# Attention by pairs of steps, with projection units in halves and a reordered front, in a fused AdaLN, attention and expert layer

**Trace summary.** The page is one execution under the profiler, slowest core; times in us unless marked ns, Lnnn a source line. Parts: engine busy times, 40 slices in busy tenths (PEclk is TensorE's granted clock), DMA queues, the critical chain, the costliest instruction groups (busy, mean ns, idle before and its releaser), DMA issues.

```text
span 1531.5 us, 23814 instructions; the slowest of 8 cores (1509.1 to 1531.5 us)
## 1 busy us (share of the span) xinstructions
PE 1381.4 (90%) x8080; PEld 718.9 (47%) x8080; DVE 586.0 (38%) x974; ACT 539.5 (35%) x799; POOL 388.4 (25%) x540
## 2 busy tenths in 40 slices
PE   3298999999999888499989999999999999999996
PEld 2144333333332244244537548557567576476453
DVE  6555465667443378123122223132232232232222
ACT  0365678787777846110211102202201111111010
POOL 2254111212121246620222121220221121212131
PEclk9999999999999999799989999999999999999998
DMA  9999144433342498997969968977978988889683
GB/s 277 236 161 114 55 107 102 134 102 110 56 70 63 75 268 284 154 155 154 162 124 185 152 150 172 165 157 165 169 162 169 184 159 154 176 166 154 141 290 109
DMA packets 67426, 235.08 MB, mean 153 GB/s; under 512 B 12000, under 2 KB 12016, under 8 KB 66928
## 3 DMA queue, kind: packets, MB, share of 16 engines
q0 software_dynamic: 43088, 155.25, 56.7%
q1 hardware_dynamic: 19616, 65.73, 13.3%
q10 hardware_dynamic: 4608, 12.58, 2.6%
HBM read 327.88 MB, written 46.19 MB: 244 GB/s over the span
## 4 chain that ended last, share of the span: by engine, by line
PE 76%; DMA 10%; ACT 4%; issue 3%; DVE 3%; POOL 1%; another core or an unknown queue 1%; ACTq 0%; SPq 0%; DVEq 0%; POOLq 0%
PE S L697 35%; PE ut L750 10%; PE z L750 8%; PE ut L506 7%; PE S L565 5%; PE z L589 5%; PE S L524 3%; PE z L594 3%; DMA wf<-wmod 3%; DMA xw<-x 3%; ACT PT L885 2%; DMA y<-XR,il_s 1%; DMA wqk<-wqk 1%; DMA ring<-wrt 1%
## 5 line engine op out<-in xcount | busy, mean ns | idle before, releaser
L931 ACT ACTIVATE sil<-S 128x384 f32<-128x384 f32 (+2 forms) x240 | 109.3, 456 | 701.5 <-PE S L697 685.7
L697 PE MATMUL S<-XgT,ring 128*128 128x384 bf16 x2048 | 337.2, 328 | 6.7 <-DVE act L1227 4.8
L1227 DVE TENSOR_TENSOR act<-sil,S 128x384 bf16<-128x384 f32 (+2 forms) x240 | 122.2, 510 | 432.1 <-PE S L697 404.9
L697 PEld LDWEIGHTS S<-XgT,ring 128*128 128x128 bf16 x2048 | 201.1, 98 | 141.1 <-issue 10.8
L697 PE MATMUL S<-Hb,shw 128*128 128x256 bf16 (+1 forms) x1792 | 229.3, 290 | 13.9 <-DVE act L1227 13.8
L885 ACT ACTIVATE PT<-S 128x1024 bf16<-128x1024 f32 x224 | 212.4, 1029 | 41.5 <-PE S L565 41.1
L697 PEld LDWEIGHTS S<-Hb,shw 128*128 128x128 bf16 x1792 | 175.6, 98 | 67.4 <-issue 21.5
L320 POOL DMA_DIRECT2D ring<-wrt x168 | 90.0, 538 | 414.4 <-PE S L697 341.3
L1342 POOL TENSOR_SCALAR_AFFINE_SELECT PT<-PT 128x256 bf16<-128x256 bf16 x128 | 69.1, 549 | 255.6 <-ACT PT L885 204.2
L565 PE MATMUL S<-Qb,Kb 64*128 64x512 bf16 (+3 forms) x640 | 114.5, 352 | 14.7 <-ACT PT L885 12.2
L506 PE MATMUL ut<-Hb,wqk 128*128 128x512 bf16 x512 | 120.2, 379 | 2.2 <-DMA wqk<-wqk 2.2
(11 more groups left out here) (114 smaller groups left out, 1293.0 us busy)
## 6 DMA issues: line engine op xcount, KB each, us to landing
ring<-wrt POOLq DMA_DIRECT2D x168, 512.0 KB, 12.8
wm<-wmod SPq DMA_DIRECT2D x32, 512.0 KB, 5.0
wbf<-wrt POOLq DMA_DIRECT2D x24, 512.0 KB, 9.6
shw<-wsh POOLq DMA_DIRECT2D x24, 512.0 KB, 11.6
ring<-wbf POOLq DMA_DIRECT2D x24, 512.0 KB, 6.9
wf<-wmod SPq DMA_DIRECT2D x16, 512.0 KB, 11.3
xt<-x ACTq DMA_DIRECT2D x16, 512.0 KB, 21.8
xw<-x SPq DMA_DIRECT2D x16, 512.0 KB, 5.8
```

The source lines that it names most:

```text
L697: mm = e.matmul(out, w[:, m * 1024 + dc * 128: m * 1024 + (dc + 1) * 128], rhs, start=(dc == 0), stop=(dc == DC - 1), skip_group_check=True)
L931: e.activation(sil[q % 2][:, 0:n], S2[q % 2][:, 0:n], AF.Silu).then_inc(a_sl, 1)
L1227: e.tensor_mul(act[:, a0 + ic * n:a0 + (ic + 1) * n], sil[q % 2][:, 0:n], S2[q % 2][:, 512:512 + n]).then_inc(v_act, 1)
```

**Old kernel.**

| what | value |
|---|---|
| median of 3 runs | 1529.32 us |
| the profiled execution's own time | 1533.06 us |
| its span on the slowest core (core 5) | 1531.5 us |
| spans of the 8 cores | 1509.1 to 1531.5 us |
| TensorE matmul busy (PE) | 1381.4 us, 90% |
| VectorE (DVE) / ScalarE (ACT) / GpSimd (POOL) busy | 38% / 35% / 25% |
| first transpose of the front | 67.44 us |
| first scores of attention | 163.01 us |
| first matmul of the output projection | 534.8 us |

**Computes.**

```python
mod = (silu(c) @ wmod).reshape(B, 6, 1, -1)
sa, ca, ga, sb, cb, gb = (mod[:, i] for i in range(6))
ga, gb = (sign(g) * maximum(abs(g), 0.25) for g in (ga, gb))
h = layernorm(x) * (1 + ca) + sa
k, q, v = h @ W_K, h @ W_Q, h @ W_V            # 16 heads of 64
attn = softmax(causal(q @ k.T) / sqrt(64))     # 2048 x 2048, per head
x = x + ga * ((attn @ v) @ W_O)
h = layernorm(x) * (1 + cb) + sb
id, score = argmax(h @ gate_w), sigmoid(max(h @ gate_w))
routed = swiglu_expert[id](h * score)          # 8 experts, 1024 -> 2048 -> 1024
x = x + gb * (swiglu_shared(h) + routed)
```

**Change tried.** The scores of two steps are issued together, then the values of two steps, then half a unit (4 of its 8 matmuls) after 16 of the 20 pairs of each head pair. Four of the eight units of head pair 0 leave the front for the attention loop, so each unit now comes closer to its use, and the last head pair carries eight halves. VectorE's copies of the units and its side work are reordered. In the front, ScalarE builds the diagonals, the loads of x are issued in between, the statistics and the scaling of tile 0 come earlier, GpSimd asks for the V weights after the thirteenth instead of the eighth modulation block, and TensorE waits for them in four parts. In the expert stage the scaling of gathered rows for expert 2 comes behind another group.

```diff
-FILL = (3, 7, 11, 17, 23, 29, 35, 39)
+HALVES = (0, 1, 2, 3, 4, 5, 7, 8, 10, 11, 13, 14, 15, 16, 17, 18)
...
# sync
+                e.wait_ge(a_nx, 8)
                 load_wm(16)
                 load_wm(17)
...
# tensor
-                def unit(u):
+                def half_unit(hu):
+                    u, half = hu // 2, hu % 2
...
-                    for dc in range(DC):
+                    for dc in range(4 * half, 4 * half + 4):
...
-                    mm.then_inc(p_u, 1)
+                    if half:
+                        mm.then_inc(p_u, 1)
...
-                    if t and t % 4 == 0:
-                        unit(2 * (t // 4 - 1))
-                        unit(2 * (t // 4 - 1) + 1)
+                    if t in (4, 8):
+                        for hu in range(t - 4, t):
+                            half_unit(hu)
                 project_v(NB - 1)
-                unit(6)
-                unit(7)
...
-                nu = 8
-                for i in range(NST + 1):
-                    if i + 2 < NST:
-                        scores(i + 2)
-                    if i:
-                        values(i - 1)
-                        if (i - 1) % NPAIR in FILL and nu < 8 * FC:
-                            unit(nu)
-                            nu += 1
+                nh = 8
+                for j in range(NST // 2):
+                    if 2 * j + 2 < NST:
+                        scores(2 * j + 2)
+                        scores(2 * j + 3)
+                    values(2 * j)
+                    values(2 * j + 1)
+                    if j % (NPAIR // 2) in HALVES and nh < 16 * FC:
+                        half_unit(nh)
+                        nh += 1
...
# scalar
+                for n in range(2 * DC):
+                    e.wait_ge(v_mod, n + 1)
...
+                    e.activation(diag[n % 2][:], identb[:], AF.Identity,
+                                 scale=modc[:, n:n + 1]).then_inc(a_dg, 1)
+                    if n in (5, 7, 10, 11):
+                        load_x((5, 7, 10, 11).index(n))
...
+                    if n == 13:
+                        spread_of(0)
+                        normal(0, xt[0][:])
...
# vector, in each head pair
                 for fc in range(FC):
                     g = fc * NTC
-                    u = 8 * (fc + 1)
+                    u = 8 * fc + 4
...
                     keep_z(g)
-                    if more:
-                        keep_unit(u)
+                    keep_unit(u)
                     if fc:
                         scale_z(g - 1)
-                    side_work(g)
-                    if more:
-                        keep_unit(u + 1)
+                    keep_unit(u + 1)
                     scale_z(g)
                     keep_z(g + 1)
-                    if more:
-                        keep_unit(u + 2)
-                    side_work(g + 1)
-                    if more:
-                        keep_unit(u + 3)
+                    keep_unit(u + 2)
+                    side_work(g)
+                    keep_unit(u + 3)
                     scale_z(g + 1)
-                    side_work(g + 2)
                     keep_z(g + 2)
                     if more:
                         keep_unit(u + 4)
+                    side_work(g + 1)
+                    if more:
                         keep_unit(u + 5)
+                    side_work(g + 2)
                     scale_z(g + 2)
+                    if more:
+                        keep_unit(u + 6)
                     side_work(g + 3)
                     if more:
-                        keep_unit(u + 6)
+                        keep_unit(u + 7)
                     keep_z(g + 3)
-                    if more:
-                        keep_unit(u + 7)
...
# gpsimd
-                e.wait_ge(v_mod, 8)
+                e.wait_ge(v_mod, 13)
                 for i in range(4):
                     e.dma_start(wv[:, i * 2048:(i + 1) * 2048],
                                 wv_h.ap()[:, i * 2048:(i + 1) * 2048]
-                                ).then_inc(ld_wv, 16)
+                                ).then_inc(ld_wv[i], 16)
                 load_qk(0)
```

More of the change, by code:

```diff
@@ L260, in build_nc @@
         d_cast = sem("d_cast")
-        ld_wv = sem("ld_wv")
+        ld_wv = [sem(f"ld_wv{i}") for i in range(4)]
         ld_qk = [sem(f"ld_qk{i}") for i in range(2)]
@@ L279, in build_nc @@
             "p_T", "a_T", "p_v", "a_v", "p_u", "v_u", "g_one", "v_eps"))
-        v_dg, p_bc, a_bc, g_ones = (sem(n) for n in (
-            "v_dg", "p_bc", "a_bc", "g_ones"))
+        a_dg, p_bc, a_bc, g_ones = (sem(n) for n in (
+            "a_dg", "p_bc", "a_bc", "g_ones"))
         p_s, a_exp, g_sel, p_pv, v_za, v_zb = (sem(n) for n in (
@@ L484, in _ @@
                     v, c = n // DC, n % DC
-                    e.wait_ge(v_dg, n + 1)
+                    e.wait_ge(a_dg, n + 1)
                     for hf in range(2):
@@ L511, in unit @@
                                       skip_group_check=True)
-                    mm.then_inc(p_u, 1)
+                    if half:
+                        mm.then_inc(p_u, 1)
                 def project_v(t):
-                    if t == 0:
-                        e.wait_ge(ld_wv, 64)
                     e.wait_ge(a_T, t + 1)
@@ L522, in project_v @@
                     for dc in range(DC):
+                        if t == 0 and dc % 2 == 0:
+                            e.wait_ge(ld_wv[dc // 2], 16)
                         for hf in range(2):
@@ L804, in _ @@
                 e.activation(c_bc[:], c_bc[:], AF.Silu).then_inc(a_sil, 1)
[L806 to L816, removed]
                 def spread_of(k):
@@ L835, in normal @@
                                  ).then_inc(a_nx, 1)
+                for n in range(2 * DC):
+                    e.wait_ge(v_mod, n + 1)
+                    if n == 0:
+                        e.wait_ge(d_id, 16)
+                    if n >= 2:
+                        e.wait_ge(p_bc, n - 1)
+                    e.activation(diag[n % 2][:], identb[:], AF.Identity,
+                                 scale=modc[:, n:n + 1]).then_inc(a_dg, 1)
+                    if n in (5, 7, 10, 11):
+                        load_x((5, 7, 10, 11).index(n))
+                    if n == 10:
+                        e.wait_ge(p_bc, DC)
+                        e.copy(sa_bc[:], S2[0][:]).then_inc(a_bc, 1)
+                    if n == 13:
+                        spread_of(0)
+                        normal(0, xt[0][:])
+                for t in range(4, NXT):
+                    load_x(t)
+                e.wait_ge(p_bc, 2 * DC)
+                e.wait_ge(v_eps, 2)
+                e.activation(ca_bc[:], S2[1][:], AF.Identity, bias=onec[:]
+                             ).then_inc(a_bc, 1)
                 def keep_hT(t):
@@ L854, in _ @@
                 for t in range(NB):
-                    spread_of(t)
-                    normal(t, xt[t % NXT][:])
+                    if t:
+                        spread_of(t)
+                        normal(t, xt[t % NXT][:])
                     if t + NXT < NB:
@@ L1024, in _ @@
                     modulate(n)
[L1025 to L1031, removed]
+                    if n == 11:
+                        e.wait_ge(ld_x[0], 16)
+                        stats(0, xt[0])
                 for t in range(NB + 1):
-                    if t < NB:
+                    if 0 < t < NB:
                         e.wait_ge(ld_x[t % NXT], 16 * (t // NXT + 1))
@@ L1039, in _ @@
                         by_row(t - 1, ca_bc)
[L1040 to L1044, removed]
+                    if t in (6, 10):
+                        keep_unit(t // 2 - 3)
+                        keep_unit(t // 2 - 2)
                 def keep_z(g):
@@ L1264, in _ @@
                         products("s", ex)
-                        if ex + 1 < E8:
+                        if 1 < ex < E8 - 1:
                             scale_rows(ex + 1)
                     products("e", ex)
-                    if ex == 0:
-                        scale_rows(1)
+                    if ex < 2:
+                        scale_rows(ex + 1)
                     if ex in SLICED:
@@ L1283, in _ @@
                 e.memset(onesf[:], 1.0).then_inc(g_ones, 1)
-                e.wait_ge(v_mod, 8)
-                for i in range(4):
-                    e.dma_start(wv[:, i * 2048:(i + 1) * 2048],
-                                wv_h.ap()[:, i * 2048:(i + 1) * 2048]
-                                ).then_inc(ld_wv, 16)
-                load_qk(0)
-                e.dma_start(gwb[:], gw_h.ap()).then_inc(d_gw, 16)
                 e.memset(Vb[:].rearrange("p (b w) -> p b w", w=VW)
                          [:, :, 64:128], 1.0).then_inc(g_one, 1)
-                load_qk(1)
                 def minus_mean(k):
@@ L1306, in plus_row @@
                     e.tensor_add(dst, xn[k % 2][:], row[:]).then_inc(g_h, 1)
+                e.wait_ge(v_mod, 13)
+                for i in range(4):
```

(11 more changed lines are left out.)

**Predicted.** Modulation weights were taken to bound the time before the first transpose, TensorE the projection, ScalarE's exponentials and TensorE in turn attention. 14 + 7 + 22 = 43 us off 1529 gave 1486 us, between 1464 and 1511.

**After the run.** Slower: a run takes 1.8% more time than it did.

The changed kernel takes 1554.38 us, the median of 5 runs (1550.4 to 1570.02), beside 1529.32 us before (5 runs, 1523.51 to 1536.73). The ratio is 1.0178, with a 95% interval of 1.0144 to 1.0213: it is slower by some 27 us, where 43 us less had been forecast.

What follows compares the result with a forecast made beforehand.

Steps and rivals of the forecast that it cites:

- The start of the front: Before the first transpose, at 67.4 us: half the bytes of a 34.42 us wait for modulation weights leave; 14 us counted.
- the 7 us of the four units that left: Projection stage, paced by TensorE: four of eight units leave it, at about 1.8 us each, saving 7 us.
- ScalarE's 70 us of idle time: Attention: ScalarE idle 41.5 and 28.8 us, nearly all waiting for scores; 22 us of it counted as gain.
- two scores ahead give two exponentials of cover: Attention: one 1.03 us exponential covers a whole unit only partly; half units take 0.9 us, with two exponentials as cover.
- The saved changes between scores and values: Attention, TensorE: half as many changes save perhaps 0.1 us a step, 32 us in 320 steps, less 7 for moved units.
- The strongest way to end slower: VectorE's fixed order puts unit copies behind side work awaiting weight loads: 75 us back, 1561 us; slower by over 0.3%: 0.08.

**Why the prediction was wrong.**

**The outcome.** The kernel became slower because attention grew from 372 to 406 us: there TensorE stood idle 60 us where it had stood idle 21, nearly all of the difference in front of scores that waited for an exponential (51 us, before 14), while its own work fell by 5 us only. The front, whose gain was to come on top, gave 5 us on the mean of the cores instead of 21, and nothing on the slowest. The largest piece of attention's loss that one edit takes back is a collision: with the two normaliser operations of ScalarE moved from step 20 to step 16 of each head pair and all else as changed, attention fell by 15 us, to 391. With that and the copies of expert weights moved out of the front, the kernel ran at 0.9938 (0.9896 to 0.998) of the time before.

**The start of the front: right in size, its reason only in part.** The forecast took 14 us off the time to the first transpose, because the value weights no longer share the transfers with the modulation weights and are about half of the bytes there. The transpose came 19 us sooner, at 48.12 us. But of sixteen loads of 512 KB that landed during that wait before, four were value weights, a quarter; five were of x, whose issue the change moves too. Which of the changes gave how much was not tried.

**From there to attention: the step that let the front's gain go.** The forecast counted this gain, and the 7 us of the four units that left, as time saved. But in the front GpSimd starts a copy of expert weights (1 MB read, half a megabyte written) with almost every tile. At the faster pace the loads of x landed after a median of 35.6 us, where they had landed after 21.8, and TensorE stood idle for 13 us twice. With the copies moved into attention the loads landed after 9.7 us, and the first scores came at 133 instead of 163 us on the slowest core. So the copies are what delays them; whether the value weights, which now come later, add to it was not tried. The Trainium skill, page DMA: Bandwidth & Descriptors, section Queues, rings and completion order, says that each DMA engine takes turns between the queues that have work; that fits a load that is slowed by a copy it does not depend on.

**Attention: the step that failed.** The forecast read ScalarE's 70 us of idle time as the room to be gained and took 22 of it, on the ground that two scores ahead give two exponentials of cover. Both halves of that fail. ScalarE waited because TensorE was full: TensorE was busy for 351 of 372 us, so only 21 us of its own waits could be had. And the cover was not there: TensorE's waits for exponentials grew from 14 to 51 us. An exponential does not cover 1.03 us either: that is the length of its record, while the starts of exponentials that follow one another are 0.90 to 0.92 us apart. A full pair gives TensorE 1.8 us of cover, and a pair with half a unit needs 2.37.

**The saved changes between scores and values: right, and paid for elsewhere.** The forecast gave 0.1 us a step, 32 us, less 7 for the moved units. Measured at the full clock, scores, scores, values, values takes 23 us less of TensorE's own time than scores, values, scores, values. What the forecast left out is that the second scores wait for the second exponential with values behind them that are ready: 25 us of new idle time. In the changed kernel the pairing is a draw, and with whole units in place of halves it was a heavy loss (the kernel before with the pairing alone: 1.037 times its time).

**The collision.** The forecast did not look at what else stands in ScalarE's list. The normaliser at step 20 takes 1.3 us at the head of the short diagonal steps. Before, in the round read here, a whole unit of 1.89 us held TensorE at that time. In the changed order TensorE stood idle there for 1.65 us in every round, and in seven of eight its clock fell to half for 3.4 us right after. That is worth 15 us: 9 of half clock and 6 of waiting. It does not need the pairing: with scores, values, scores, values in its place TensorE waits three times at that point, 0.25, 0.81 and 0.82 us, and the clock falls all the same.

**The sum.** Attention grew by 34 us: 15 for the collision, 7 for the four units (at 1.8 us each), 2 for the pairing (25 of waits less 23 saved). The 10 that are left show with the pairing undone and the normaliser moved: TensorE then stood idle 29 us where it did before 21, and needed 2 us more than the moved units explain. The idle time has a place: values wait 11 us for their exponential or for the mask behind it, where they waited 2 before. In that order they stand behind scores two steps ahead, before behind scores three steps ahead. That this one step is the cause is read from the waits; no run tried it alone.

**The strongest way to end slower did not happen.** The forecast named VectorE's fixed order, with 75 us of held units. TensorE waited for VectorE for 0.2 us in all of attention. That its time of 1561 us lies near the measured one is chance.

**What to carry to other kernels.**

Idle time on an engine that waits for a full one is no room: take the room from the idle time of the engine that is full, here 21 us and not 70. When the order of one engine's list changes, go through the lists of the engines that it now waits for, one operation at a time, over the shortest steps of the loop, since two operations of 1.3 us together, once in each of eight rounds, cost 15 us here. And when a stage is made faster, look at what is issued at its pace: here the copies came with each tile and took the transfers that the faster stage needed.

**What the runs showed of the hardware.**

- Scores with 64 rows between products with 128 rows: scores after scores of full width start 0.22 us apart, scores to values 0.32 us, values to values 0.22 and values to scores 0.31 us. Each change costs about 0.1 us; over all of attention, some 320 changes fewer saved 23 us, 0.07 us each. The Trainium skill, page TensorEngine Tiling (Array Packing), section Key Properties, says that a change of tiling mode drains TensorE; the trace agrees.
- TensorE's clock fell without any long pause: a stretch of 3.5 us with 1.80 us of work and one wait of 1.65 us came before 3.4 us at half clock. With the pairing undone, waits of 0.25, 0.81 and 0.82 us within 2.7 us did the same. In the kernel with the pairing alone, the mean granted clock over 441 us of attention was 0.93.
- Exponentials of 128x1024 whose records last 1.02 us start 0.90 to 0.92 us apart when they follow one another: two of them span 1.94 us.
- Loads of 512 KB of x landed after a median of 35.6 us while GpSimd issued copies of expert weights beside them, and after 9.7 us when those copies were moved away.
